# Diagonal pieces of causal maxima: five of eight masked on VectorE, the maxima's splits moved to GpSimd, one signal per slot, another table of slots

## The chip, the cores and the metric

The kernel runs on one core of a Trainium2 chip (trn2). The metric is the device time of one execution in microseconds (us). Engines are named as in the profile: PE is TensorE (PEld its weight loads), DVE is VectorE, ACT is ScalarE, POOL is GpSimd, SP is SyncE, whose queue (SPq) issues the DMAs.

## The reference, cut to what matters

```python
# x: (2, 1024, 512) float32; 32 heads of 16, so scale = 16 ** -0.5
xn = _layernorm(x)
qkv = clip(einsum('bsd,ed->bse', xn, w_qkv), -8, 8)
q, k, v = split(qkv, 3);  q = layer_norm(q, q_ln_w, q_ln_b);  k = layer_norm(k, k_ln_w, k_ln_b)
scores = einsum('bqhd,bkhd->bhqk', q, k) * scale
scores = where(rel <= 0, scores + slopes[:, None, None] * rel, -inf)      # rel = key - query, ALiBi
attn = einsum('bhqk,bkhd->bqhd', softmax(scores), v).reshape(B, S, D)
s = einsum('bsd,ed->bse', attn, w_out)
g = silu(xn @ W.T + bias + lora(xn))
out = x + s * g
```

The change touches only the causal mask on the way to the softmax's maxima: each query row needs the largest of its allowed scores before the exponentials are taken.

## The kernel before

Three stages follow each other. `project_stage` normalises x, makes q, k, v and the gate's input by matmuls, and stores q and k, turned and cut in two float32r parts, in DRAM. `attend_stage` works on 16 quads (4 heads of one batch row each). `combine_stage` projects the result and adds it.

In `attend_stage` scores are computed twice. First come the **maxima**: for each of the 8 query blocks of 128 rows, a matmul pair (two heads at once, on the upper and lower 64 rows of the array) writes scores with the queries on partitions into two PSUM banks, and DVE takes each row's maximum (`tensor_reduce`, L1225) into a column of `top`. The list `MAX` cuts a quad's maxima into 19 slots, numbered k = 0 to 18 here. A slot is one matmul pair, or several narrow ones, and two reductions, so there are 38 reductions in a quad. A piece (p, qb, kc) holds query block qb against the 512 keys of chunk kc. If it lies on the diagonal, its last 128 columns need the causal mask, which PE adds by bfloat16 matmuls of constant tiles (`mask_k`, `mask_q`, L1061) into the same bank: 4 of 128 columns for a slot of one piece. Three slots of several pieces take 4 of 512 columns. Eight slots are single diagonal pieces.

When slot k = 5 (END0) is reduced, DVE cuts the first four columns per head of `top` into two negated float32r parts (`split`, L1236 and L1238). When slot k = 18 (END1) is reduced, it joins the two key chunks by a maximum (L1231) and cuts the other four. PE transposes each result (L1119), ACT copies it (L971), and SP writes it by DMA into rows of `qT`, against rows of ones in `kT`.

Then come the **exponentials**: matmuls with the keys on partitions (L1096), where those rows subtract the maximum, Exp on ACT (L1000, L1002), an `affine_select` on POOL that zeroes what lies above the diagonal (L960), and P·V on PE (L1113). A quad has 12 units u = 0 to 11; units 0 to 7 belong to the current quad, units 8 to 11 to the next.

The order is fixed by hand. A step runs through the units, and `SLOTS` says how many maxima slots of the next quad follow each unit's first and second half; P·V lags by two units. Slot r of a step is k = 5 + r of the next quad up to r = 13, and k = 0 to 4 of the quad after it for r = 14 to 18. r = 19 (`TURN_R`) is the turning of the finished output: 8 transposes (L1132) into two banks, a reciprocal and a multiplication by DVE for each bank (`normalise`, L1245 and L1248). All scores pass through a ring of 7 PSUM banks in program order: before PE writes place i of the ring (`bank_free`) it waits for the engine that reads place i - 7, DVE (`red_done`) or ACT (`exp_done`). PE signals each of a slot's two banks by its own semaphore:

```python
for g in range(2):
    v.wait_ge(red_out[g], slot + 1)
    ...
    v.tensor_reduce(dst, src, AX.X, ALU.max).then_inc(red_done, 1)
```

The rows of c = 0 are transposed by PE at the start of unit 2 and those of c = 1 at the start of unit 9 (`ROWS_U`). POOL's queue in a step is: copy the next quad's v (L940), then the `affine_select` of units 1, 3, 5, 7, 8, 9, 10 and 11, each behind a wait for its exponentials.

## Time and profile before

| | |
|---|---|
| median of 3 runs | 758.82 us (755.79 to 777.14) |
| the profiled execution's own time | 755.87 us |
| its span, first to last instruction | 754.1 us |
| mean granted TensorE clock | 0.975 |
| busy share of the span: PE, DVE, ACT, POOL | 94%, 76%, 57%, 20% |
| projection / opening of the attention / its steps / combination | about 0 to 234 / 234 to 264 / 264 to 698 / 698 to 754 us |

The shares are means over stages with different limits. In the attention's steps the ends of matmuls are modelled, so that PE shows no idle time there even while its weight loads wait; the waits of PEld and of DVE tell more. The chain of waits that ended last reaches back only through the combination, which the change does not touch.

### The profile page before, as it was taken

To read this page: it belongs to the slowest core of one execution; us is meant where nothing else is said; L and a number is where in the kernel's file an instruction comes from. 1 tells how busy PE (TensorE), PEld (TensorE's weight loads), DVE (VectorE), ACT (ScalarE), POOL (GpSimd) and SP (SyncE) were. 2 spreads that over 40 slices of the span, in tenths; PEclk is the share of its full clock that TensorE was granted. 3 is DMA by queue.
4 is the path that set the end of the run, shared out by engine and by line. 5 is a ranking of instruction groups with operands and counts; after the bars stand their busy time and mean duration, and the time that the engine had idled before them with its cause. 6 is when DMAs were issued, how large, how long until landed. Compare 5 with 4: busy or idle time off the path is not lost. (4 is left out here: it accounts for less than half of the span.)

```text
span 754.1 us, 16804 instructions
## 1 busy us (share of the span) xinstructions
PE 712.1 (94%) x5263; PEld 442.0 (59%) x5263; DVE 572.0 (76%) x1089; ACT 427.2 (57%) x902; POOL 152.1 (20%) x247
## 2 busy tenths in 40 slices
PE   3799999999997599999999999999999999998997
PEld 2588888888884254455545455545545444443786
DVE  1666565666656869998998999999899899962675
ACT  3202433333324067877777787787777778777432
POOL 4001212121215021122212112112221211221210
PEclk9799999999999589999999999999999999999999
DMA  9502333232384843462454265256236335100444
GB/s 307 196 14 84 106 105 116 94 126 69 114 144 138 156 81 56 74 95 47 53 95 63 33 95 81 39 71 93 48 50 95 62 39 94 59 3 0 136 159 152
DMA packets 43804, 68.70 MB, mean 91 GB/s; under 512 B 10060, under 2 KB 27676, under 8 KB 43716
## 3 DMA queue, kind: packets, MB, share of 16 engines
q1 hardware_dynamic: 43700, 65.05, 40.7%
q0 software_dynamic: 64, 3.15, 1.0%
q8 instruction: 22, 0.36, 0.2%
q14 instruction: 18, 0.15, 0.1%
HBM read 44.90 MB, written 24.12 MB: 92 GB/s over the span
## 5 line engine op out<-in xcount | busy, mean ns | idle before, releaser
L1225 DVE TENSOR_REDUCE top<-psum 128x1 f32<-128x512 f32 (+3 forms) x608 | 360.8, 656 | 31.8 <-PE psum L1061 14.4
L1000 ACT ACTIVATE prob<-psum 128x512 f32<-128x512 f32 (+1 forms) x512 | 255.9, 583 | 96.3 <-PE psum L1096 95.9
L1113 PE MATMUL psum<-prob,vq 128*32 128x512 f32 (+3 forms) x1536 | 163.6, 498 | 1.9 <-POOL prob L960 1.5
L1075 PE MATMUL psum<-kT,qT 60*128 60x512 f32 (+3 forms) x768 | 155.9, 414 | 5.9 <-DVE top L1225 3.5
L1096 PE MATMUL psum<-qT,kT 63*128 63x512 f32 (+3 forms) x768 | 155.4, 402 | 5.6 <-DMA qT<-mrow 4.1
L1096 PEld LDWEIGHTS psum<-qT,kT 63*128 63x128 f32 x768 | 80.2, 186 | 128.3 <-DVE top L1225 60.8
L960 POOL TENSOR_SCALAR_AFFINE_SELECT prob<-prob 128x512 f32<-128x512 f32 x128 | 81.2, 634 | 358.4 <-ACT prob L1000 245.4
L1075 PEld LDWEIGHTS psum<-kT,qT 60*128 60x128 f32 x768 | 82.3, 193 | 37.2 <-DVE top L1225 10.1
L1061 PE MATMUL psum<-mask_k,mask_q 64*128 64x128 bf16 (+1 forms) x704 | 76.7, 273 | 4.0 <-PEq L509 2.5
L342 POOL TENSOR_TENSOR part<-full,part 128x512 fp32r<-128x512 f32 x32 | 41.3, 1289 | 192.4 <-ACT part L338 192.3
L670 PE MATMUL psum<-wt_hi,xT_hi 128*128 128x512 f32 x256 | 73.1, 407 | 1.3 <-DVE wt_lo L753 1.3
L670 PE MATMUL psum<-wt_hi,xT_lo 128*128 128x512 f32 x256 | 68.9, 391 | 0.0
L670 PE MATMUL psum<-wt_lo,xT_hi 128*128 128x512 f32 x256 | 68.6, 390 | 0.0
L1002 ACT ACTIVATE prob<-psum 128x512 f32<-128x512 f32 (+1 forms) x128 | 56.3, 501 | 2.2 <-PE psum L1096 0.7
L334 ACT ACTIVATE full<-psum,ln 128x256 f32<-128x256 f32 x64 | 32.6, 559 | 43.5 <-PE psum L324 32.4
L670 PEld LDWEIGHTS psum<-wt_lo,xT_hi 128*128 128x128 f32 x256 | 48.1, 188 | 10.6
L670 PEld LDWEIGHTS psum<-wt_hi,xT_lo 128*128 128x128 f32 x256 | 48.1, 188 | 10.3
L1113 PEld LDWEIGHTS psum<-prob,vq 128*32 128x32 f32 x1536 | 30.2, 108 | 39.1 <-issue 19.0
L670 PEld LDWEIGHTS psum<-wt_hi,xT_hi 128*128 128x128 f32 x256 | 44.8, 189 | 8.3 <-DVE wt_lo L753 1.4
L790 DVE TENSOR_SCALAR qk<-psum 128x512 f32<-128x512 f32 x32 | 22.2, 692 | 31.0 <-PE psum L670 31.0
L1061 PEld LDWEIGHTS psum<-mask_k,mask_q 64*128 64x128 bf16 x704 | 26.2, 97 | 26.7 <-issue 17.5
L600 ACT ACTIVATE sd<-mv,eps 128x1 f32<-128x1 f32 x16 | 4.7, 295 | 57.7 <-DVE mv L733 57.7
(96 smaller groups left out, 567.3 us busy)
## 6 DMA issues: line engine op xcount, KB each, us to landing
kT<-k_scratch SPq DMA_DIRECT2D x96, 128.0 KB
qT<-q_scratch SPq DMA_DIRECT2D x96, 128.0 KB
q_scratch<-part SPq DMA_DIRECT2D x32, 256.0 KB, 2.2
k_scratch<-part SPq DMA_DIRECT2D x32, 256.0 KB, 2.2
xt<-_attn_hidden_states_dram SPq DMA_DIRECT2D x16, 256.0 KB, 2.7
xc<-_attn_hidden_states_dram SPq DMA_DIRECT2D x16, 256.0 KB, 2.7
out_dram<-y SPq DMA_DIRECT2D x16, 256.0 KB, 2.0
z_all<-in_L_attn_w_qkv_dram SPq DMA_DIRECT2D x2, 1024.0 KB, 6.8
```

The source lines that it names most:

```text
L334: act.activation(self.full[par][:, x, :], self.qk_bank[par][:, x * 2 * P:(x + 1) * 2 * P], ACT.Identity, bias=self.ln[:, 2 * i + 1, c:c + ...
L342: pool.tensor_tensor(self.part[1][par][:, :, :], self.full[par][:, :, :], self.part[0][par][:, :, :].bitcast(F32), ALU.subtract).then_inc( ...
L670: mm = pe.matmul(out_bank[which], a[t % 2][:, c, :], w[:, c, wcols], start=(j == 0 and c == 0), stop=(j == 2 and c == DC - 1))
L790: v.tensor_scalar(pair[:, i, t % 2, :], out_bank[i], -CLIP, CLIP, ALU.max, ALU.min).then_inc(qk_clip, 1)
L960: pool.affine_select(out=prob[u % NPROB][:, :, 0:P], in_=prob[u % NPROB][:, :, 0:P], compare_op=ALU.is_ge, fill=0.0, base=0, pattern=[[0, ...
L1000: act.activation(prob[u % NPROB][:, 2 * j + g, 0:w], src[:, 0:w], ACT.Exp).then_inc(exp_done, 1)
L1002: act.activation(prob[u % NPROB][:, g:QH:2, 0:w], src[:, 0:2 * w].rearrange("r (p w) -> r p w", p=2), ACT.Exp).then_inc(exp_done, 1)
L1061: return pe.matmul(dst, mask_q[j][rows, P * g:P * (g + 1)], src, start=start, stop=stop)
L1075: mm = pe.matmul(banks[g][:, x * w:(x + 1) * w], qT[s][rows, p, qb * P:(qb + 1) * P], kT[s][rows, p, kc * CW:kc * CW + w], start=not sever ...
L1096: mm = pe.matmul(ring[(at + g) % RING][:, k * w:(k + 1) * w], kT[s][rows, p, kb * P:(kb + 1) * P], qT[s][rows, p, q0:q0 + w], start=True, ...
L1113: mm = pe.matmul(out_t[32 * h:32 * h + 32, q0 - CW * c:q0 - CW * c + w], vq[s][:, kb, h, :], prob[u % NPROB][:, h, 0:w], start=(u == first ...
L1225: v.tensor_reduce(dst, src, AX.X, ALU.max).then_inc(red_done, 1)
```

## The change

1. **Masks.** Five of the eight single diagonal slots (list `ADDED`: k = 4, 5, 14, 17, 18; 14 is 384 columns wide, the others 512) lose their mask matmuls. DVE handles their banks by `tensor_tensor_reduce`: it adds a constant tile `causal` in SBUF (0 below the diagonal, -1e30 above), writes the sum back to PSUM over the scores, and writes the maximum to `top`. Its wait is taken by a separate `sem_inc` ahead of the pair.
2. **Splits.** POOL makes the parts by a copy and a subtraction, not negated (the rows of ones become minus ones). DVE keeps the join, into a new tile `top1`. POOL's waits for this stand ahead of the `affine_select` of unit 1 (c = 0) and of unit 8 (c = 1). DVE gets waits on POOL's and its own results (`m_cols`, `m_joined`).
3. **One signal per slot.** PE signals after the last matmul of a slot, and DVE waits once. `normalise` takes one reciprocal over both banks, so it waits for all 8 transposes.
4. **Slots.** Unit 5 gets (0, 3) for (0, 2), unit 6 (0, 1) for (1, 1), unit 7 (1, 1) for (0, 2), unit 8 (0, 2) for (0, 1), and unit 9 (1, 0) for (2, 0). So k = 17 comes after the first half of unit 7, and k = 1 moves ahead of unit 9's transpose of rows.
5. **Set-up.** POOL makes `causal` once (a memset and an `affine_select`) early in the projection.

```diff
+ADDED = [(0, 3), (1, 3), (1, 6), (0, 7), (1, 7)]
+
+
+def added(pieces):
+    p, qb, kc = pieces[0]
+    return len(pieces) == 1 and kc == qb // 4 and (p, qb) in ADDED
...
-SLOTS = [(1, 1), (0, 1), (1, 1), (0, 1), (1, 1), (0, 2), (1, 1), (0, 2), (0, 1), (2, 0), (2, 0), (1, 0)]
+SLOTS = [(1, 1), (0, 1), (1, 1), (0, 1), (1, 1), (0, 3), (0, 1), (1, 1), (0, 2), (1, 0), (2, 0), (1, 0)]
...
+                pool.memset(causal[:, :], 0.0).then_inc(causal_set, 1)
+                pool.wait_ge(causal_set, 1)
+                pool.affine_select(out=causal[:, :], in_=causal[:, :], compare_op=ALU.is_ge, fill=MASKED, base=CW - P,
+                                   pattern=[[-1, CW]], channel_multiplier=1).then_inc(causal_set, 1)
+                pool.memset(ones[:, :], -1.0).then_inc(quad_in.ones_set, 1)
...
+                def split(c, quad):
+
+                    m = top1[:, :, :, :] if c else top[:, :, :, 0:4]
+                    hi, lo = (mcol[c][:, :, :, x, :] for x in range(2))
+                    pool.tensor_copy(hi, m).then_inc(m_high, 1)
+                    pool.wait_ge(m_high, 2 * quad + c + 1)
+                    pool.tensor_tensor(lo, m, hi.bitcast(F32), ALU.subtract).then_inc(m_cols[c], 1)
+
...
+                            pool.wait_ge(red_done, 2 * slot + 2)
+                        else:
+                            pool.wait_ge(m_joined, n + quad + 1)
+                        pool.sem_inc(unit_seen, 1)
+                        split(0 if k == END0 else 1, n + quad)
+
                 def step(n, s, i, left):
...
+                    done = 0
                     for u in range(NU):
+                        if u == NU - 1 or is_diag(u):
+                            here = PLACES if u == NU - 1 else EXP_AT[u, unit_pairs(u) - 1]
+                            splits(n, left, done, here)
+                            done = here
...
-                    w, n, diag = piece_cols(qb, kc), len(pieces), kc == qb // 4
+                    w, n, diag = piece_cols(qb, kc), len(pieces), kc == qb // 4 and not added(pieces)
...
-                            if x == n - 1 and (several or not diag):
-                                mm.then_inc(red_out[g], 1)
...
-                                if j == 1:
-                                    mm.then_inc(red_out[g], 1)
+                    mm.then_inc(red_out, 1)
...
+                    v.wait_ge(red_out, slot + 1)
+                    diag = added(pieces)
+                    if diag:
+                        v.sem_inc(slot_seen, 1)
                     for g in range(2):
-                        v.wait_ge(red_out[g], slot + 1)
-                        src = banks[g][:, 0:n * w]
+                        src = psum[:, (at + g) % RING, 0:n * w]
+                        if diag:
+                            v.tensor_tensor_reduce(src, src, causal[:, CW - w:CW], 1.0, MASKED, ALU.add, ALU.max,
+                                                   top[:, g, p, e:e + 1]).then_inc(red_done, 1)
...
+                def join(quad, slots):
 
                     v.wait_ge(red_done, 2 * slots)
-                     .then_inc(m_cols[c], 1)
-
-                def normalise(n, slot, banks):
+                    if not isinstance(quad, int) or quad:
+                        v.wait_ge(m_cols[1], quad)
+                    v.tensor_tensor(top1[:, :, :, :], top[:, :, :, 4:8], top[:, :, :, 8:12], ALU.max).then_inc(m_joined, 1)
+
+                def normalise(n, slot, at):
+                    v.wait_ge(red_out, slot + 1)
+                    o = psum[:, at % RING:at % RING + 2, :].rearrange("p c (b h x) -> p (c b) h x", b=4, h=QH)
+                    v.reciprocal(inv[:, :, :], o[:, :, :, HD]).then_inc(inv_done, 1)
+                    v.wait_ge(inv_done, n + 1)
+                    dst = attn[:, bass.ds(n, 1), :, :].rearrange("p a b (h d) -> p (a b) h d", h=QH)
                     for c in range(2):
-                        v.wait_ge(red_out[c], slot + 1)
-                        o = banks[c].rearrange("p (b h x) -> p b h x", b=4, h=QH)
-                        v.reciprocal(inv[:, 4 * c:4 * c + 4, :], o[:, :, :, HD]).then_inc(inv_done, 1)
-                        v.wait_ge(inv_done, 2 * n + c + 1)
-                        dst = attn[:, bass.ds(n, 1), 4 * c:4 * c + 4, :].rearrange("p a b (h d) -> p (a b) h d", h=QH)
-                        v.tensor_tensor(dst, o[:, :, :, 0:HD], inv[:, 4 * c:4 * c + 4, :].unsqueeze(3).broadcast_to([P, 4, QH, HD]),
+                        b = slice(4 * c, 4 * c + 4)
+                        v.tensor_tensor(dst[:, b, :, :], o[:, b, :, 0:HD], inv[:, b, :].unsqueeze(3).broadcast_to([P, 4, QH, HD]),
                                         ALU.mult).then_inc(red_done, 1)
...
+                    if k == 0 and (not isinstance(quad, int) or quad):
+                        v.wait_ge(m_cols[0], quad)
+                        v.wait_ge(m_joined, quad)
+                    maxima(slot, at, MAX[k])
                     if k == END1:
-                        split(1, 3 * quad + 1, slot + 1)
+                        join(quad, slot + 1)
...
```

## Rows read from the trace of the kernel before

**Rows 1.** One step's window: length, then busy of PE, PEld, DVE, ACT, POOL; clock, DMA.

```profile
401.99:428.92 26.93, 26.93 (x248) 13.60 (x248) 24.66 (x48) 20.25 (x45) 5.63 (x9) 1.00 0.49 67
```

**Rows 2.** Window that holds the last step, same columns.

```profile
650.00:700.00 50.00, 44.23 (x366) 19.78 (x365) 26.96 (x54) 37.89 (x80) 11.32 (x19) 1.00 0.05 16
```

**Rows 3.** PEld's waits over ten steps (320 to 590): us, times, longest.

```profile
PEld psum L1096 <- DVE top L1225: 41.8, 60, 0.8
PEld psum L1096 <- ACT prob L1000: 18.9, 30, 0.8
```

**Rows 4.** DVE's waits over the same ten steps.

```profile
DVE top L1225 <- PE psum L1061: 7.3, 20, 0.5
DVE inv L1245 <- PE psum L1132: 3.9, 10, 0.4
DVE top L1225 <- PE psum L1075: 2.5, 10, 0.3
```

**Rows 5.** PE at the first exponentials.

```profile
263.64 1.22 PE L1096 MATMUL psum<-qT,kT 63*128 63x512 f32 x4 [4.15 <-DMA qT<-mrow]
```

**Rows 6.** DVE's last operation of the opening.

```profile
261.60 0.18 DVE L1238 SCALAR_TENSOR_TENSOR mcol<-top,mcol 128x16 fp32r<-128x16 f32 x1
```

**Rows 7.** DVE over one step: start us, us, engine, line, operation.

```profile
409.79 1.29 DVE L1225 TENSOR_REDUCE top<-psum 128x1 f32<-128x512 f32 x2 [0.20 <-PE psum L1061]
411.11 0.17 DVE L1236 TENSOR_SCALAR mcol<-top 128x16 fp32r<-128x16 f32 x1
411.32 0.18 DVE L1238 SCALAR_TENSOR_TENSOR mcol<-top,mcol 128x16 fp32r<-128x16 f32 x1
411.42 13.40 DVE L1225 TENSOR_REDUCE top<-psum 128x1 f32<-128x512 f32 x22
425.34 2.48 DVE L1225 TENSOR_REDUCE top<-psum 128x1 f32<-128x512 f32 x4 [0.52 <-PE psum L1061]
427.86 0.17 DVE L1231 TENSOR_TENSOR top<-top 128x16 f32<-128x16 f32 x1
...
428.28 0.18 DVE L1238 SCALAR_TENSOR_TENSOR mcol<-top,mcol 128x16 fp32r<-128x16 f32 x1
428.70 0.69 DVE L1225 TENSOR_REDUCE top<-psum 128x4 f32<-128x512 f32 x1 [0.24 <-PE psum L1075]
```

**Rows 8.** DVE at the turning of the output.

```profile
434.93 0.26 DVE L1245 RECIPROCAL inv<-psum 128x16 f32<-128x16 f32 x1 [0.39 <-PE psum L1132]
...
435.68 0.25 DVE L1245 RECIPROCAL inv<-psum 128x16 f32<-128x16 f32 x1
436.07 0.42 DVE L1248 TENSOR_TENSOR v_all<-psum,inv 128x256 f32 x1
```

**Rows 9.** PE's eight transposes there.

```profile
434.23 1.09 PE L1132 MATMUL psum<-ident,oT 128*128 128x128 f32 x8
```

**Rows 10.** DVE: two subtractions of a PSUM and an SBUF input.

```profile
678.05 1.28 DVE L1289 TENSOR_TENSOR qT<-psum,kT 128x512 fp32r<-128x512 f32 x2
```

**Rows 11.** Small operations of DVE that follow without a wait.

```profile
36.52 0.23 DVE L772 TENSOR_SCALAR ln<-psum 128x8 f32<-128x8 f32 x2
```

**Rows 12.** PE around slot k = 17 and the rows' transpose.

```profile
424.77 0.40 PE L1075 MATMUL psum<-kT,qT 60*128 60x512 f32 x2
425.02 0.29 PE L1061 MATMUL psum<-mask_k,mask_q 64*128 64x128 bf16 x4
425.11 0.47 PE L1075 MATMUL psum<-kT,qT 60*128 60x512 f32 x2
...
428.60 0.28 PE L1119 MATMUL psum<-ident,mcol 128*32 128x128 f32 x1
```

**Rows 13.** POOL at the two splits, and its copy.

```profile
409.78 0.61 POOL L940 COPY vq<-v_all 128x512 f32 x1
...
429.10 0.63 POOL L960 TENSOR_SCALAR_AFFINE_SELECT prob<-prob 128x512 f32<-128x512 f32 x1 [1.97 <-ACT prob L1000]
```

**Rows 14.** The sums of two SBUF tiles in the combination, min/median/max ns.

```profile
L1415 DVE TENSOR_TENSOR y<-prod,xc x16: 691/1044/1104, 703.3 to 750.9; 128x512 f32<-128x512 f32 x16
```

More of the change, by code:

```diff
@@ L425, in load_rows, with project_stage @@
                     .then_inc(self.ones_in, 16)
-def project_stage(nc, sem, bank, turner, quad_in, v_all, z_all, ident, mask_q, mask_k, qT0, kT0, ones,
+def project_stage(nc, sem, bank, turner, quad_in, v_all, z_all, ident, mask_q, mask_k, causal, qT0, kT0, ones,
                   x_in, w_qkv, q_w, q_b, k_w, k_b, lora_a, lora_b, ffn_w, ffn_bias, lora_w):
@@ L944, in _, with splits @@
                     turner.gpsimd(pool, *turner.last_pair(k))
+                def split(c, quad):
[4 more added lines that the diff above has]
+                    pool.tensor_tensor(lo, m, hi.bitcast(F32), ALU.subtract).then_inc(m_cols[c], 1)
+                def splits(n, left, before, after):
+                    for r in range(NRED):
+                        if r == TURN_R or not has_slot(left, r) or not before <= RED_AT[r] < after:
+                            continue
+                        quad, k = slot_at(r)
+                        if left == LAST or k not in (END0, END1):
+                            continue
+                        slot = red_base(n, left) + count(left, "red", RED_AT[r]) // 2
+                        if k == END0:
+                            pool.wait_ge(red_done, 2 * slot + 2)
[3 more added lines that the diff above has]
+                        split(0 if k == END0 else 1, n + quad)
                 def step(n, s, i, left):
@@ L1225, in maxima @@
                         v.tensor_reduce(dst, src, AX.X, ALU.max).then_inc(red_done, 1)
-                def split(c, chain, slots):
+                def join(quad, slots):
                     v.wait_ge(red_done, 2 * slots)
-                    if c == 1:
-                        v.tensor_tensor(top[:, :, :, 4:8], top[:, :, :, 4:8], top[:, :, :, 8:12], ALU.max).then_inc(m_chain, 1)
-                        chain += 1
-                        v.wait_ge(m_chain, chain)
-                    m = top[:, :, :, 4 * c:4 * c + 4]
-                    hi, lo = (mcol[c][:, :, :, x, :] for x in range(2))
-                    v.tensor_scalar(hi, m, -1.0, None, ALU.mult).then_inc(m_chain, 1)
-                    v.wait_ge(m_chain, chain + 1)
-                    v.scalar_tensor_tensor(out=lo, in0=m, scalar=-1.0, in1=hi.bitcast(F32), op0=ALU.mult, op1=ALU.subtract)\
-                     .then_inc(m_cols[c], 1)
```

52 lines of the change are left out of this document (27 added, 25 removed).

## The prediction

> **What bounds the kernel now.** I read the busy time by stage first. The attention's steps take most of the time, and only they and the opening before them change. One step lasts 26.93 us, and DVE is busy 24.66 us of it; ACT has 20.25, POOL 5.63, PE's weight loads 13.60 [rows 1]. Around the last step, where no maxima are left from 670 on, DVE falls to 26.96 us of 50 and is no bound [rows 2]. PE's own 26.93 is modelled, so I read the waits. PE's weight loads of the exponentials wait 41.8 us in ten steps for a bank that a reduction holds, and 18.9 us for one that ACT holds [rows 3]. DVE waits for PE only 7.3 + 3.9 + 2.5 = 13.7 us in the same ten steps [rows 4], 1.37 us a step. So DVE is the engine at its limit and PE the one that is held back, though DVE still starves a little. The time of a step is DVE's work (24.66), its own chain gaps (26.93 - 24.66 - 1.37 = 0.90) and its starvation (1.37).
>
> The opening doesn't count. The first exponentials start at 263.64, held 4.15 us by the DMA of the maxima's rows [rows 5], while DVE's last operation of the opening ends at 261.60 + 0.18 = 261.78 [rows 6]. So 1.86 us of slack hides what DVE gains or loses there, but not a later DMA. From 263.64 to the last transpose of rows near 670 there are 15 steps, and a step's change counts 15 times.
>
> **The change part by part, per step.** Reductions of 512 columns follow each other every (2.48 - 0.69) / 3 = 0.60 us [rows 7]; I call that the spacing.
>
> Split of c = 0 leaves DVE. Two reductions from 409.79 on would let the next start at 410.99; it starts at 411.42 behind the two small operations [rows 7]. Gain 0.43.
>
> Split of c = 1 shrinks to the join. Four reductions from 425.34 end their spacings at 427.74. The third small operation is at 428.28 and a reduction can follow 0.10 later (as 411.42 follows 411.32), so it costs 0.64 [rows 7]. The join still starts 0.12 late (427.86). The next slot, k = 0, now waits for it: 0.21 more, the distance of two small operations that wait for each other (411.11 to 411.32) [rows 7]. At least one of these waits stands alone ahead of its instruction. What that costs I take from the reciprocal: it ends at 435.68 + 0.25 = 435.93, and the product behind its lone wait starts at 436.07, 0.14 later [rows 8], against 0.03 between 411.11 + 0.17 = 411.28 and 411.32 [rows 7]: 0.11 more. The join costs 0.12 + 0.21 + 0.11 = 0.44. Gain 0.20.
>
> `normalise` loses one reciprocal and its wait, 436.07 - 435.68 = 0.39 [rows 8]. It now waits for all eight transposes, which come in 1.09 us [rows 9], so the second four come about 0.44 later than the first, and at this place DVE starves in every one of the ten steps (10 times, 3.9 us) [rows 4]. Net 0, within 0.2 either way.
>
> The masks on DVE: ten reductions a step become add-and-maximum. The stream should cost as much as before. A tensor_tensor from PSUM and SBUF follows its like at (1.28 - 0.69) = 0.59 [rows 10], the reduction's spacing. Not shown are the write to PSUM and the reading out of the maximum behind the stream, x us an instruction. From below x = 0: a reduction gives its result within its spacing. From above, for a small operation that must wait for the stream: its 0.12 late start and 0.10 to the next (427.86 against 427.74; 411.32 to 411.42) [rows 7], about 0.21. A small operation that doesn't wait follows its like 0.07 us later (two in 0.23, about 0.16 long each) [rows 11]. The read-out is nearest to that one, since it comes from the same engine in order and needs nobody's signal; I take 0.08. Cost 0.8, ends 0 and 2.1.
>
> The Trainium skill, "VectorE: DVE Perf Modes", section "Two Vector instructions with no wait between them", says that an op which also writes out its accumulator is two instructions. That speaks for an x above zero; the sum above has it already, and no row here shows such a pair.
>
> DVE's starvation. The largest wait of a step is 0.52 at 425.34, ahead of k = 17 [rows 7]: both last slots came in unit 7's second half. The new table puts k = 17 ahead of the preceding P·V, so I count this wait gone. The wait of 0.20 at 409.79, ahead of k = 5 [rows 7], loses its mask: the signal came with the masks' end at 425.02 + 0.29 = 425.31 in the like slot, instead of with the matmul's at 424.77 + 0.40 = 425.17 [rows 12]: 0.14 gained. Unit 6 now has one slot only, but three slots, six reductions or about 3 us of DVE work, stand ahead of it. PE saves 0.1 to 0.2 a slot (the next pair starts 0.34 after 424.77 [rows 12]), worth 0.5 to 1.0 a step. As PE is held by DVE anyway [rows 3], nearly all of it falls into waits; it shortens DVE's remaining ones, most at the turning behind k = 4, by 0.1. One signal per slot costs nothing where both matmuls start together, and a lone wait ahead of the new instruction costs 0.11 in the one or two slots where DVE starves. Together 0.52 + 0.14 + 0.1 - 0.06 for new gaps = 0.7 gained, 0.1 lost.
>
> POOL. Two small operations for each split and its own hop between them. For c = 1 POOL is idle for 1.97 us up to 429.10 [rows 13], which covers the place at 427.9. For c = 0 its copy ends at 409.78 + 0.61 = 410.39 [rows 13], before k = 5 is reduced at 411.08 [rows 7]. So POOL costs nothing by itself. The parts come perhaps 0.3 us later than from DVE. For c = 1 PE took them at 428.60 [rows 12], just behind the split's end at 428.46 [rows 7]; now slot k = 1 stands between, which covers that. If it didn't, PE would wait 0.3. `affine_select` queued behind POOL's new waits serves P·V two units later, so it has room. The set-up of `causal` is over in the projection, where POOL idles.
>
> Sum per step: -0.43 - 0.20 + 0 - 0.7 + 0.1 + 0.8 = -0.43. Times 15: -6.5 us. The profiled execution took 755.87 us, so 749.4, and I forecast **749 us**. That execution is the fastest of those shown; the median of the three is 0.4% above it. Break-even is at x = 0.12.
>
> **The rivals.**
>
> A, slower: the read-out must wait for the stream to drain. Place: DVE, ten times a step; it decides from x = 0.12 on. At x = 0.21 the step changes by -1.23 + 2.1 = +0.87, +13 us: 769. For it: every dependent pair in the trace shows such a gap (0.12 and 0.21) [rows 7]. Against: this pair needs no semaphore.
>
> B, more relief: with x at 0 to 0.07 and DVE's waits nearly gone (1.37 less 0.2), the step gains 0.43 + 0.20 + 1.1 - 0.1 - 0.3 (x = 0.03) = 1.33, or 20 us: 736. For it: DVE is the bound, PE and ACT have room [rows 1, 3]. Against: the waits at the turning get the longer wait for both banks.
>
> C, half rate: the two-input stream with a result takes two passes an element. Ten instructions of about 0.5 us more are +5, less 1.23: +3.8 a step, +57 us: 812. Against it: tensor_tensor runs at full rate from PSUM and SBUF, and even with both inputs in SBUF its shortest takes 691 ns [rows 10, 14].
>
> The Trainium skill, "Vector Engine (DVE) Microarchitecture Reference", section "Points that are easy to get wrong", states that a two-source op of this shape halves its throughput when neither source is bfloat16 and both lie in SBUF, as no port is left for the accumulator. Here one source is PSUM, so by its wording the rule doesn't apply; if it did, C's time would be the result.
>
> D, nothing moves: the rows' parts from POOL come late and PE waits before unit 9 or unit 2 in each step, 0.3 to 0.5 us, which takes DVE's gain back: 755.
>
> **How the numbers follow.** Forecast 0.50 (743 to 757), A 0.17 (757 to 778: it reaches past its 769 if the lone waits cost more), B 0.20 (732 to 743), C 0.06, D 0.07 (753 to 758). The range 736 to 772 leaves out C, the top of A and the lower third of B, together 0.17. Within 2%, about what a measurement of this kernel can tell from no change, is 743.6 to 774.0 around the median. Faster: B and the forecast's lower edge, 0.23. Slower: C and the last of A, 0.10. Same: 0.67.
>
> **What the profile would show.** A step near 26.5 us, with DVE's split operations gone and one join left. The distance between two add-and-maximum instructions of 512 columns is 0.60 + x: 0.68 if I am right, 0.81 for A, over 1.1 for C. DVE's wait ahead of k = 17 is gone, the one at the turning is about 0.8 instead of 0.39, and PE's 128-column masks are 12 a step instead of 32. The transpose of rows waits for POOL if D holds. The prediction fails by x, or if the new table opens a wait in unit 6 or 8 as long as the one it closes.

## The result, and the profile after

The changed kernel takes 753.32 us (median of 20 runs, 750.02 to 756.88), the kernel before 764.13 (20 runs, 754.36 to 783.11). The ratio is 0.9924, interval 0.9895 to 0.9953: 0.76% less, about 5.7 us, where the sum gave 6.5. All ratios leave out runs more than 1.5% above the fastest of their kernel, so this one is nearer to 1 than the quotient of the two medians. The number forecast, 749, missed, and the terms behind it missed by more, as the experiments show. The profiled execution took 754.59 us against 755.87, with a span of 752.8 and a clock of 0.972.

I measure a **step** as the distance between two transposes of the rows of c = 1 by PE (L1119 before, L1165 after), and give the first step of a profile and the median of the other 14. Before: 27.64 and 26.91 us. After: 31.09 and 26.54. So the 14 later steps give 376.25 - 370.59 = 5.7 us back, and the first one takes 3.45 of it. Behind the last of these transposes the kernel after needs 752.8 - 667.81 = 85.0 us and the one before 754.1 - 670.31 = 83.8, another 1.2 us lost. These two executions therefore differ by 1.3 us only; that the 14 steps and the ratio both come to 5.7 us is chance.

One step of the kernel after and the window that holds the last one; the columns are those of [rows 1], and the lines answer to [rows 1, 2]:

```profile
402.39:428.92 26.53, 26.43 (x232) 13.09 (x228) 24.10 (x52) 20.28 (x46) 6.47 (x14) 1.00 0.49 68
...
650.00:700.00 50.00, 42.32 (x336) 19.62 (x333) 24.60 (x53) 37.35 (x78) 10.79 (x20) 1.00 0.04 11
```

DVE's waits over ten steps (323.57 to 588.98), for [rows 4]:

```profile
DVE top L1278 <- PE psum L1124: 8.1, 11, 0.7
DVE inv L1290 <- PE psum L1178: 5.7, 10, 0.6
DVE psum L1269 <- PE psum L1124: 4.1, 10, 0.4
DVE top L1278 <- PE psum L1110: 3.2, 17, 0.2
```

They are 21.1 us, 2.11 a step, where they were 1.37. DVE's time without waits fell from 26.93 - 1.37 = 25.56 to 26.54 - 2.11 = 24.43 us, by 1.13, and two thirds of that came back as waiting. That is not what one expects of the engine that is the bound; the probe p1 below tests it. PEld's waits over the same steps, for [rows 3], are no smaller for DVE's banks (50.2 against 41.8):

```profile
PEld psum L1142 <- DVE top L1278: 33.4, 50, 0.8
PEld psum L1142 <- DVE top L1269: 16.8, 20, 0.8
PEld psum L1142 <- ACT prob L1049: 16.6, 30, 0.8
...
PEld psum L1165 <- POOL mcol L972: 2.4, 10, 0.2
```

DVE around slots k = 17 and 18, for [rows 7]. Every add-and-maximum is two operations now, the stream and a reading of the accumulator:

```profile
425.55 0.69 DVE L1269 CUSTOM_DVE_ANT_0 psum<-psum,causal 128x512 f32<-128x512 f32 x1
426.15 0.14 DVE L1269 DVE_READ_ACCUMULATOR2_ANT top<- 128x1 f32 x1
426.15 0.73 DVE L1269 CUSTOM_DVE_ANT_0 psum<-psum,causal 128x512 f32<-128x512 f32 x1
426.80 0.14 DVE L1269 DVE_READ_ACCUMULATOR2_ANT top<- 128x1 f32 x1
426.85 0.70 DVE L1269 CUSTOM_DVE_ANT_0 psum<-psum,causal 128x512 f32<-128x512 f32 x1
...
428.12 0.14 DVE L1269 DVE_READ_ACCUMULATOR2_ANT top<- 128x1 f32 x1
428.29 0.17 DVE L1285 TENSOR_TENSOR top<-top 128x16 f32<-128x16 f32 x1
429.21 3.42 DVE L1278 TENSOR_REDUCE top<-psum 128x4 f32<-128x512 f32 x6 [0.74 <-PE psum L1124]
```

A pair takes 426.85 - 425.55 = 1.30 us, where two reductions took 1.20. The wait ahead of k = 17 is gone; behind the join there is one of 0.74 instead of 0.24. The spacing is 0.65 us, so x is 0.05.

The turning of the output, for [rows 8]:

```profile
409.20 0.36 DVE L1290 RECIPROCAL inv<-psum 128x32 f32<-128x32 f32 x1 [0.57 <-PE psum L1178]
409.70 0.76 DVE L1295 TENSOR_TENSOR v_all<-psum,inv 128x256 f32 x2
410.87 0.70 DVE L1269 CUSTOM_DVE_ANT_0 psum<-psum,causal 128x512 f32<-128x512 f32 x1 [0.41 <-PE psum L1124]
```

POOL's parts of c = 1, and PE's masks in the page's costliest groups (384 where there were 704):

```profile
428.64 0.20 POOL L970 CAST mcol<-top 128x16 fp32r<-128x16 f32 x1 [0.29 <-DVE top L1285]
428.92 0.22 POOL L972 TENSOR_TENSOR mcol<-top,mcol 128x16 fp32r<-128x16 f32 x1
```

```profile
L1110 PE MATMUL psum<-mask_k,mask_q 64*128 64x512 bf16 (+1 forms) x384 | 50.5, 316 | 2.1 <-PEq L522 1.2 <-DVE top L1278 0.9
```

PE in the first step, and a window whose clock is the last column but two:

```profile
290.87 0.90 PE L1142 MATMUL psum<-qT,kT 63*128 63x512 f32 x2 [2.35 <-DMA qT<-mrow]
```

```profile
290.00:295.00 5.00, 4.13 (x18) 1.39 (x18) 0.30 (x3) 1.69 (x4) 0.62 (x3) 0.57 0.00 0
```

The exponentials wait 2.35 us for the maxima's rows, and then PE runs at a granted clock of 0.57 in the mean, so part of the time on the lower level of 1.2 GHz.

### The profile page after: what moved, and what is told of

It reads as the page before. It is cut to its first block and busy times, and to the rows that moved or that the text cites. A ratio compares the mean times of both kernels' runs of the same rounds, so it can differ in the third digit from the quotient of the medians.

```text
span 752.8 us, 16441 instructions
## 1 busy us (share of the span) xinstructions
PE 705.0 (94%) x4943; PEld 434.5 (58%) x4943; DVE 561.8 (75%) x1169; ACT 428.1 (57%) x902; POOL 166.5 (22%) x313
## 5 line engine op out<-in xcount | busy, mean ns | idle before, releaser
L1278 DVE TENSOR_REDUCE top<-psum 128x1 f32<-128x512 f32 (+3 forms) x448 | 266.8, 656 | 32.2 <-PE psum L1124 23.7
L1124 PE MATMUL psum<-kT,qT 60*128 60x512 f32 (+3 forms) x768 | 160.8, 411 | 6.2 <-DVE top L1269 2.6
L1142 PE MATMUL psum<-qT,kT 63*128 63x512 f32 (+3 forms) x768 | 147.1, 404 | 10.0 <-DMA qT<-mrow 5.7
L1142 PEld LDWEIGHTS psum<-qT,kT 63*128 63x128 f32 x768 | 76.1, 186 | 137.8 <-DVE top L1278 49.5
L1124 PEld LDWEIGHTS psum<-kT,qT 60*128 60x128 f32 x768 | 89.6, 194 | 40.3 <-issue 8.3
L1269 DVE CUSTOM_DVE_ANT_0 psum<-psum,causal 128x512 f32<-128x512 f32 (+1 forms) x160 | 102.6, 687 | 8.6 <-PE psum L1124 8.6
L346 ACT ACTIVATE full<-psum,ln 128x256 f32<-128x256 f32 x64 | 32.6, 559 | 44.5 <-PE psum L336 33.4
L1110 PE MATMUL psum<-mask_k,mask_q 64*128 64x512 bf16 (+1 forms) x384 | 50.5, 316 | 2.1 <-PEq L522 1.2
```

The lines of the kernel that those rows point to most:

```text
L1110: return pe.matmul(dst, mask_q[j][rows, P * g:P * (g + 1)], src, start=start, stop=stop)
L1124: mm = pe.matmul(banks[g][:, x * w:(x + 1) * w], qT[s][rows, p, qb * P:(qb + 1) * P], kT[s][rows, p, kc * CW:kc * CW + w], start=not sever ...
L1142: mm = pe.matmul(ring[(at + g) % RING][:, k * w:(k + 1) * w], kT[s][rows, p, kb * P:(kb + 1) * P], qT[s][rows, p, q0:q0 + w], start=True, ...
L1269: v.tensor_tensor_reduce(src, src, causal[:, CW - w:CW], 1.0, MASKED, ALU.add, ALU.max, top[:, g, p, e:e + 1]).then_inc(red_done, 1)
```

## Experiments

Steps are as defined above. The ratios are to the kernel before.

### The parts of the change

`f3_splits_signal_only`: the kernel after with `ADDED = []` and the old `SLOTS`.

```diff
-ADDED = [(0, 3), (1, 3), (1, 6), (0, 7), (1, 7)]
+ADDED = []
```

> The changed kernel with the list of added pieces empty (all masks on PE again) and the old table of slots: what is left of the change is the splits on GpSimd, the join, one signal per slot and one reciprocal. The prediction's theory, DVE is the bound: its work falls by 0.43 + 0.20 a step and the turning is even, so the step goes from 26.92 to about 26.3 us. Theory ring: DVE's work falls by about 1 us, but DVE and PE hold each other through the seven banks, so that half or more of it comes back as DVE's wait for PE: step 26.5 to 26.8, DVE's waits 1.8 or more a step against 1.37.

`f4_after_old_slots`: the old `SLOTS` alone.

```diff
-SLOTS = [(1, 1), (0, 1), (1, 1), (0, 1), (1, 1), (0, 3), (0, 1), (1, 1), (0, 2), (1, 0), (2, 0), (1, 0)]
+SLOTS = [(1, 1), (0, 1), (1, 1), (0, 1), (1, 1), (0, 2), (1, 1), (0, 2), (0, 1), (2, 0), (2, 0), (1, 0)]
```

> The changed kernel with the old table of slots. The prediction counted 0.52 us a step for the wait ahead of k = 17 that the new table closes, so the step would be 26.54 + 0.5 = 27.0. Theory ring: the new table only moved the wait (now 0.73 ahead of k = 0), so the step is 26.5 to 26.7 with the old one too; with POOL's later parts PE may also wait ahead of the transpose of the c = 1 rows, by up to 0.5, as only one slot stands between.

`f5_masks_on_pe`: `ADDED = []` alone, with the new table.

> The changed kernel with all masks on PE again (list of added pieces empty), new table kept. Together with the runs with the old table (27.03 with masks on PE, 26.98 with five on DVE) it separates table and masks. Theory table: the table alone gives the gain, step 26.5 to 26.6, as the masks' move was worth 0.05 with the old table. Rival, theory masks: with the new table DVE's and PE's waits are elsewhere and the move matters, step 26.75 or more (the prediction's terms: moving the masks costs DVE 0.3 at the measured price and shortens waits by 0.24, even).

`g1_signal_only`: the kernel before with one signal per slot and one reciprocal.

```diff
-                        v.wait_ge(red_out[g], slot + 1)
+                    v.wait_ge(red_out, slot + 1)
```

> The kernel before with one part of the change: one signal per slot and one reciprocal for both banks at the turning; splits on DVE, masks on PE, old table. The three parts splits, signal and reciprocal together made the step 27.03 us against 26.91. Theory signal: DVE starting its first reduction only when both banks are signalled, and the turning only when all eight transposes are done, costs more than the reciprocal saves: step 27.0 to 27.3, DVE's waits at the turning 0.8 instead of 0.39. Rival, theory splits: it is the splits that cost, and this kernel's step is 26.9 or less.

`g3_pool_splits_only`: the kernel before with POOL's `split` and DVE's `join`.

```diff
-                    if k == END0:
-                        split(0, 3 * quad, slot + 1)
...
-                        split(1, 3 * quad + 1, slot + 1)
+                        join(quad, slot + 1)
```

> The kernel before with the other part alone: splits on GpSimd and the join on DVE; two signals per slot, two reciprocals, masks on PE, old table. Theory signal: the 0.6 us of DVE's work that leaves are gained at least in part, step 26.3 to 26.7. Rival, theory splits: the parts come from GpSimd later than from DVE, PE waits for them ahead of the transpose of the c = 1 rows (0.3 to 0.5 us a step, seen as idle time before that transpose), and what DVE gains is lost to k = 0 behind it: step 26.9 to 27.2.

| kernel | splits on POOL | one signal | masks on DVE | new table | time, ratio | median step |
|---|---|---|---|---|---|---|
| before | | | | | 764.13 | 26.91 |
| g3 | x | | | | 758.34, 0.9997 [0.9945, 1.0048] | 26.76 |
| g1 | | x | | | 775.6, none given | 27.23 |
| f3 | x | x | | | 767.03, 1.0155 [1.0102, 1.0207] | 27.03 |
| f4 | x | x | x | | 759.89, 1.0035 [1.0013, 1.0056] | 26.98 |
| f5 | x | x | | x | 768.49, 1.0162 [1.0117, 1.0206] | 27.06 |
| after | x | x | x | x | 753.32, 0.9924 [0.9895, 0.9953] | 26.54 |

(The four runs of g1 lie between 762.73 and 780.07 us, too far apart for a ratio; apart from three long steps its steps agree among themselves. Each step is read from one profile.) The splits on POOL are worth 0.15 us a step, not 0.63. One signal with one reciprocal costs 0.32, not nothing: DVE's wait ahead of the reciprocal doubles, from 3.9 us in ten steps [rows 4] to 8.2. The masks alone (f3 to f4) give 0.05, the table alone (f3 to f5) -0.03, and the two together 0.49. They work only as a pair. Of the forecasts, g1's theory signal came true, f5's rival (masks) too, and f4 came at the 27.0 of the prediction's own term. f3 missed both of its forecasts (26.3, and 26.5 to 26.8), and g3 lies between its two. The times of g1, g3, f3 and f5 are also longer than their steps say; that is told below.

### Which engine bounds a step

`p1_half_reductions`: plain one-piece reductions read every second column. It leaves half of those scores out of the maxima.

```diff
+                            src = src[:, 0:w:2]
```

> A probe: the changed kernel in which the plain reductions of one piece read every second column only, so half of those scores are left out of the maxima. It takes 14 reductions of 512 and 6 of 384 columns to half their length, 14 x 0.27 + 6 x 0.20 = 5.0 us of DVE's work a step, and touches nothing else. Theory DVE (the prediction's): DVE is the engine at its limit, so the step falls by most of it until PE or ACT is the bound, to 24 us or less. Rival, theory ring: PE is near its own limit too, and order and banks hold the two together; the step stays above 25 us and DVE's waits for PE grow from 2.1 to over 5 us.

Measured: 749.97 us (one run), median step 26.41. Ten steps of it, then DVE's waits and PEld's for DVE's banks there:

```profile
320.46:584.55 264.09, 264.09 (x2263) 126.72 (x2261) 191.06 (x521) 202.85 (x440) 64.98 (x131) 1.00 0.46 69
```

```profile
DVE top L1279 <- PE psum L1124: 38.5, 61, 0.9
DVE top L1279 <- PE psum L1110: 14.4, 20, 0.8
DVE inv L1291 <- PE psum L1178: 9.8, 10, 1.0
DVE psum L1269 <- PE psum L1124: 7.5, 20, 0.4
```

```profile
PEld psum L1142 <- DVE top L1279: 37.7, 50, 0.8
...
PEld psum L1142 <- DVE top L1269: 8.4, 10, 0.8
```

DVE is busy 191 of 264 us instead of 241 (columns as in [rows 1]), 5.0 us a step less, and the step falls by 0.13. DVE's waits grow to 70.2 us in ten steps, as the rival had it (over 5 a step). This decides it: DVE's amount of work is not the bound. PEld's waits for DVE's banks, on which the prediction built, hardly change: 37.7 + 8.4 = 46.1 us, against 50.2 in the kernel after.

`p3_pairs_twice`: ten slots do their matmul pair twice, 20 matmuls of 512 columns a step more on PE.

```diff
+                            if n == 1 and (kc == 0 and qb >= 4 or qb == 7):
+                                pe.matmul(banks[g][:, x * w:(x + 1) * w], qT[s][rows, p, qb * P:(qb + 1) * P],
+                                          kT[s][rows, p, kc * CW:kc * CW + w], start=True, stop=True)
```

> The kernel after, with the matmul pair of ten slots done twice into the same banks (the eight plain slots with the first 512 keys and the slots of the last queries), so 20 matmuls of 512 columns more on TensorE a step, about 0.22 us of its time each for two that overlap by halves of the array, some 2.2 to 4.4 us; nothing is added on VectorE. Theory P (TensorE is the bound or as close to it as VectorE): the median step grows from 26.54 us by 1.8 us or more, to 28.4 or above, and VectorE's waits grow by as much. Theory Q (VectorE is the bound, as the prediction had it, and TensorE waits for banks): the step stays under 27.1 and TensorE's waits shrink. By the way it gives TensorE as many instructions a step as the kernel before: if its loop's turns then show steps 5 to 8 us longer, the count of TensorE's instructions is what makes these; if not, something else is.

Measured: 777.84 us (one run), median step 28.20, ten steps of 282.13:

```profile
323.66:605.79 282.13, 282.13 (x2463) 141.77 (x2461) 245.08 (x521) 207.57 (x440) 64.72 (x131) 1.00 0.44 64
```

The step grows by 1.66 us. That is 0.2 short of theory P's 28.4, and far from theory Q's 27.1. It is three quarters of the 2.2 us that the 20 matmuls were given at least, by the expectation's estimate of 0.22 us a pair. (PE's busy row is full here and nearly full in the kernel after, so its growth only repeats the step's.) DVE's waits grow by 1.0 us a step, not by as much as the step. So most of what is put on PE shows, and what is taken from DVE hardly at all. That PE's work alone sets the step is not shown by this: p1's PE row is full at 26.41 us a step, and c1 below does the same number of matmuls in 26.21; and the masks taken from PE gave 0.05 with the old table (f3 to f4).

### The first step

`f1_after_rows_first`, `f2_before_rows_first`: in the kernel after and in the one before, SP issues the rows' transfers of c = 0 ahead of the load of the next quad's queries.

```diff
-                    if 2 <= left < FIRST:
-
-                        sp.wait_ge(exp_done, exp_base(n, left) + 1)
-                        sp.sem_inc(seen, 1)
-                        quad_in.load(sp, n + 2, new, qT[new], 0)
...
+                        if c == 0 and 2 <= left < FIRST:
+                            sp.wait_ge(exp_done, exp_base(n, left) + 1)
+                            sp.sem_inc(seen, 1)
+                            quad_in.load(sp, n + 2, new, qT[new], 0)
```

> The changed kernel, with SP's queue reordered in every step: the DMAs of the c = 0 rows are issued ahead of the load of the q part two quads on, instead of behind it. Theory DMA: the changed kernel loses its first step (31.09 us between the first two transposes of c = 1 rows, against 27.64 before and 26.54 in later steps) because those rows come by DMA at a fixed time, PE waits 2.35 us for them, and the granted clock then is at half for 6.8 us; with the rows issued about 5 us earlier that wait goes, the first step is below 27.5, and the time is 3 to 4 us below the changed kernel's (ratio to the kernel before 0.985 to 0.990). Rival: the half clock comes from the opening and not from that wait; then the first step stays near 30 and the time at 0.992.

> The kernel before, with the same reordering of SP's queue and nothing else. Theory DMA: before the change PE came to the first exponentials of the second quad just as the rows had landed, so nothing is gained: first step 27.2 to 27.8, ratio 0.998 to 1.002. Rival: the late load of q holds the maxima two quads on (k = 0), steps become longer by 0.1 us or more and the ratio is above 1.003.

f1: 752.96 us, 0.9947 [0.9927, 0.9968], first step 26.89, median 26.55. f2: 757.11, 0.9976 [0.992, 1.0032], 30.50 and 26.91. In f1 the wait in the first step and the lower clock behind it are gone, as expected, but the 3 to 4 us that this was to save did not come: the median time is the same as after's. PE has the lower clock for 3.4 us at 667 instead, behind the last measured step. In f2, where there was nothing to mend, the first step was longer, not shorter. Its trace shows PE's clock at 0.50 from 264 to 277 us, inside that step; in the kernel before it is 0.50 from 266 to 270 and 1.00 from 270 to 294. Why the opening's lower clock lasts longer in one execution than in another is open, and it makes a first step read from a single profile a weak measure.

### Two signals again

`c1_two_signals`: the kernel after with the signals and reciprocals of before.

```diff
-                    v.wait_ge(red_out, slot + 1)
...
+                        v.wait_ge(red_out[g], slot + 1)
```

> The kernel after, with two signals for each slot (one for each bank) and two reciprocals restored; masks, splits, join and the new table as after. Theory P (every engine of a step is close to its limit and what the single signal costs is what it cost in the kernel before, where it took the step from 26.91 to 27.23 us): the median step falls from 26.54 to about 26.2 us, 15 steps give 4 to 5 us, time near 749, ratio to the kernel before 0.985 to 0.989; VectorE's waits fall from 2.1 us a step to about 1.5, the wait ahead of the reciprocal (0.6 us each) to under 0.2. Theory Q (what bounds the step is TensorE's own sequence, and the single signal costs only where VectorE is short of time, which it is less of with the splits on GpSimd): the step stays at 26.5 or above, ratio 0.991 to 0.995, although VectorE's waits fall.

Measured: 747.53 us (747.21 to 748.01, 4 runs), 0.9842 [0.978, 0.9904], median step 26.21: theory P, its step to 0.01 and its time 1.5 us better than forecast. DVE's waits are 12.3 us in ten steps. The turning there:

```profile
405.32 0.26 DVE L1295 RECIPROCAL inv<-psum 128x16 f32<-128x16 f32 x1
405.73 0.42 DVE L1298 TENSOR_TENSOR v_all<-psum,inv 128x256 f32 x1
406.07 0.25 DVE L1295 RECIPROCAL inv<-psum 128x16 f32<-128x16 f32 x1
406.46 0.42 DVE L1298 TENSOR_TENSOR v_all<-psum,inv 128x256 f32 x1
407.09 0.70 DVE L1273 CUSTOM_DVE_ANT_0 psum<-psum,causal 128x512 f32<-128x512 f32 x1 [0.20 <-PE psum L1124]
```

`c4_one_reciprocal`: c1, but one reciprocal for both banks.

```diff
+                    v.wait_ge(red_out[0], slot + 1)
+                    v.wait_ge(red_out[1], slot + 1)
...
-                        v.reciprocal(inv[:, 4 * c:4 * c + 4, :], o[:, :, :, HD]).then_inc(inv_done, 1)
+                    v.reciprocal(inv[:, :, :], o[:, :, :, HD]).then_inc(inv_done, 1)
```

> The kernel with two signals for each slot (the run before, step 26.21 us), but with the one reciprocal of 32 columns for both banks, which waits for both signals. It parts the 0.33 us that the two together gave back. Theory R (the reciprocal does it: it waits for the second half of the turned output, 0.57 us, where a reciprocal for each half starts after the first): the step is 26.4 to 26.55 and the wait ahead of the reciprocal is 0.5 to 0.6 us again. Theory S (the signals do it: with one signal for a slot each reduction pair begins when TensorE's second matmul ends, 0.1 to 0.2 us later): the step is 26.15 to 26.3, and the wait ahead of the reciprocal costs only what VectorE saves by doing one reciprocal less.

Measured: 752.33 us, 0.9911 [0.9871, 0.995], median step 26.55: theory R. The whole 0.33 us is the one reciprocal's, and the two signals by themselves gave nothing. PEld's three largest waits, 33.4, 16.8 and 16.6 us in ten steps, are the same in c1 as in the kernel after, though c1's step is 0.33 shorter. PE's weight loads show where it goes, for the pair of k = 5 behind the turning:

```profile
410.17 0.18 PEld L1124 LDWEIGHTS psum<-kT,qT 60*128 60x128 f32 x1 [0.21 <-ACT prob L1051]
410.58 0.18 PEld L1124 LDWEIGHTS psum<-kT,qT 60*128 60x128 f32 x1 [0.23 <-DVE v_all L1300]
```

In the ring the turned output has places 80 and 81 of 84, and k = 5 of the next step has 2 and 3, which are 86 and 87. The second needs place 87 - 7 = 80, the first half of the turned output. With one reciprocal its product comes later, and PE waits for it: from the start of the pair of k = 5 to the next P·V it is 0.75 us in the kernel after (409.85 to 410.60), 0.84 in c4 and 0.50 in c1 (406.40 to 406.90). That is 0.25 and 0.34 more than in c1, most or all of the difference. Unlike the waits above, this short one of a weight load does cost time.

### More masks on DVE, and the turns of the loop

`f6_all_eight`, `c2_all_eight_two_signals`: all eight single diagonal pieces, in the kernel after and in c1. `c3_rows_first_too`: c2 with f1's edit. `c5_six_two_signals`: six pieces in c1.

```diff
-ADDED = [(0, 3), (1, 3), (1, 6), (0, 7), (1, 7)]
+ADDED = [(p, q) for p in range(2) for q in (2, 3, 6, 7)]
```

> The kernel after, with the other three single diagonal pieces masked by VectorE too: TensorE loses 12 matmuls of 128 columns a step, VectorE gets three pairs of add-and-maximum in place of three pairs of plain maxima. Theory P (TensorE is near the bound): the step falls from 26.54 by 0.1 to 0.4 us, ratio to the kernel before 0.984 to 0.991. Theory Q (VectorE is the bound, each pair costs it 0.05 to 0.1 more): the step rises by 0.1 to 0.3 us, ratio 0.994 to 0.999.

> The kernel with two signals for each slot, and all eight single diagonal pieces masked by VectorE: the step was 26.21 us with five, and three more took it from 26.54 to 26.44 with one signal. Theory P (TensorE is the bound or close to it): 26.05 to 26.2 us, time 744.5 to 747.5, ratio to the kernel before 0.980 to 0.986. Theory Q (with two signals VectorE, busy 24.3 us of each step, has no room left): the step is at or above 26.25, time 748 or more.

> The kernel above, and SyncE issues the transfers of the first maxima's rows ahead of the next quad's queries. The first step was 28.65 us with two signals and 26.89 where the rows went first. If the late rows cost the time that the profile shows: first step 26.5 to 27, time 1 to 2 us below the kernel above. If what is won there is lost again (the next quad's queries arrive later, or the clock falls elsewhere): within 0.5 us of it.

`i1_twelve_more_incs`: c1 with twelve more semaphore increments a step.

```diff
-                        if diag:
+                        if diag or n == 1 and kc == 0 and qb in (4, 5, 6):
                             v.sem_inc(slot_seen, 1)
```

> The kernel with two signals for each slot and five pieces masked by VectorE (26.21 us a step, 747.5 us), with nothing changed but twelve semaphore increments more a step on VectorE, ahead of plain reductions: its loop body of three steps gets as long, in instructions, as that of the kernel with all eight pieces (36 more), without a change of any other engine's work. Theory L (the length of VectorE's loop body is what stalls it for 4.8 us at each of the loop's turns): three or more steps of 32 us or more, waits of VectorE named issue of 4 us or more, its instruction queue moves 30 packets or more in place of 20, time 764 or more. Theory M (something of the three more masked pieces does it): no step over 27 us after the first, 20 or 21 packets, 747 to 753 us with the increments' own cost of at most 0.4 us a step.

> Two signals for each slot and six pieces masked by VectorE, those of five and the first pair's of the sixth block of queries: 12 instructions more in VectorE's loop body than with five, 24 fewer than with eight. The median step falls by a third of the 0.12 us that three more pieces gave, to 26.15 to 26.2. If the body is still short enough, 746.5 to 748.5 us; if not, long steps at the loop's turns and 763 or more.

| kernel | time, ratio | median step | long steps | q8 | q14 |
|---|---|---|---|---|---|
| before | 764.13 | 26.91 | none | 22 | 18 |
| after | 753.32, 0.9924 | 26.54 | none | 21 | 20 |
| c1 | 747.53, 0.9842 | 26.21 | none | 21 | 20 |
| f6 | 752.93, 0.9907 [0.9843, 0.9972] | 26.44 | none | 21 | 20 |
| p3 | 777.84 | 28.20 | none | 22 | 20 |
| c2 | 768.08, 1.0124 [1.006, 1.0188] | 26.09 | 32.8, 32.8, 33.1 | 21 | 36 |
| c3 | 765.81, 1.0103 [1.0062, 1.0144] | 26.09 | 33.7, 33.3, 31.3 | 21 | 36 |
| i1 | 774.69, 1.0249 [1.0199, 1.0299] | 26.44 | 34.5, 35.1, 34.0 | 21 | 36 |
| c5 | 779.28, 1.0328 [1.0262, 1.0395] | 26.32 | 35.1, 35.7, 36.0 | 48 | 20 |
| g1 | 775.6 | 27.23 | 32.9, 35.2, 34.5 | 49 | 18 |
| g3 | 758.34, 0.9997 | 26.76 | 31.6, 32.8, 31.7 | 49 | 19 |
| f5 | 768.49, 1.0162 | 27.06 | 34.4, 34.6 | 40 | 19 |
| f3 | 767.03, 1.0155 | 27.03 | 31.9 | 31 | 19 |
| f2 | 757.11, 0.9976 | 26.91 | 33.0 | 31 | 18 |

Long steps are those more than 4 us above the median, the first step left out. The last two columns are packets of the two instruction queues in the profile page's list of DMA queues (packets, MB, share), here of c2 and of g1:

```profile
q8 instruction: 21, 0.34, 0.2%
q14 instruction: 36, 0.29, 0.2%
```

```profile
q8 instruction: 49, 0.80, 0.5%
q14 instruction: 18, 0.15, 0.1%
```

Three more masks do lower the median step, from 26.54 to 26.44 and from 26.21 to 26.09, as theory P said. But c2's time is 20 us above theory P's 744.5 to 747.5, though its step is P's: in it every third step, where the loop over three steps turns, is 6.7 us longer, up to the loop's end (c3 the same; its first step is 26.75 against c2's 29.39, and its time 2.3 us less, on the same chip, though the two kernels' runs overlap). DVE waits there for nothing that the profile shows. The first line is c2's wait at such a turn, the second fence that of i1, where only the length of DVE's program was changed, the third PE's in c5:

```profile
361.77 0.70 DVE L1273 CUSTOM_DVE_ANT_0 psum<-psum,causal 128x512 f32<-128x512 f32 x1 [4.84 <-issue]
```

```profile
360.93 0.70 DVE L1273 CUSTOM_DVE_ANT_0 psum<-psum,causal 128x512 f32<-128x512 f32 x1 [5.42 <-issue]
```

```profile
356.80 0.18 PEld L1145 LDWEIGHTS psum<-qT,kT 63*128 63x128 f32 x1 [3.63 <-issue]
```

So i1 is theory L (its increments also cost 26.44 - 26.21 = 0.23 us a step). In every profile with long steps, and in no other, an instruction queue moves more packets: q14 where DVE waits, q8 where PE waits. i1 shows that DVE's length is enough to set it off. Counted as rows of the trace over one turn of the loop (three steps), DVE has 311 in i1, c2 and c3, where q14 moves more, and at most 287 (c5) in all others, where it doesn't. For PE length alone is no rule. With q8 stalls there are 1775 or 1776 rows in g1, g3, f3, f5 and f2 but 1631 in c5; without them 1775 in the kernel before and p3 (one run) and 1655 in c1. c5 lies in its second forecast by its time (763 or more) but not for the reason given, since DVE's body was short enough and PE stalled. Its median step, forecast at 26.15 to 26.2, is 26.32, above c1's 26.21; the cause of that is open.

### The best version

`c6_two_signals_rows_first`: c1 with f1's edit.

> The kernel with two signals for each slot and five pieces masked by VectorE (747.5 us, first step 28.65), and SyncE issues the transfers of the first maxima's rows ahead of the next quad's queries. If the late rows of the first step are in the measured time: first step 26.5 to 27, time 745 to 746.5 us. If the time is lost again elsewhere, as with the kernel after (752.96 against 753.32): 747 to 748.5. The other engines' programs are unchanged, so no long steps at the loop's turns.

Measured: 745.35 us (744.89 to 747.32, 6 runs), 0.9814 [0.9756, 0.9871], first step 26.89, median 26.22. It beats both kernels. Against c1 its median is 2.2 us less, and five of its six runs lie below all of c1's, though on another chip. That this is the 28.65 - 26.89 = 1.8 us of the first step is not shown: the wait of 2.70 us for the rows in c1's first step is gone, but in the profiled execution the opening's lower clock lasts longer (0.50 from 268 to 272.5, where c1 has 1.00 from 266 on), the first step starts at 267.94 instead of 266.26, and it ends at 294.82 against 294.91. The two profiled executions take 747.32 and 747.21 us. It is the version to keep, by its median.

## Why the prediction was wrong

**The step that failed** is the one on which the rest stood: "So DVE is the engine at its limit and PE the one that is held back". It read PEld's waits for banks that DVE holds [rows 3] as PE being held. But these are waits of weight loads, beside matmuls that run: PE is busy 26.93 of 26.93 us in [rows 1]. With 5.0 us less on DVE the step fell by 0.13, and those waits stayed (p1); with 20 more matmuls on PE it grew by 1.66 (p3). DVE counts only at a few places, where PE needs a bank that DVE still has, or the reverse. I set the full row of PE aside as modelled; it proves nothing alone, but it was reason to doubt the reading of the waits.

Term by term, a step:

| term | predicted | measured |
|---|---|---|
| splits off DVE | -0.43 - 0.20 = -0.63 | -0.15 (before to g3) |
| one signal, one reciprocal | 0 | +0.32 (before to g1); of the 0.33 in the kernel after, all is the reciprocal's (c4) |
| masks with their read-out, table, starvation, lone waits | +0.8 - 0.7 + 0.1 = +0.2 | -0.49 (f3 to after) |
| sum | -0.43 | -0.37 |

The terms' errors cancelled, so that the sum came near was luck: 0.48 of gain from the splits didn't come and 0.32 of cost wasn't seen, while the masks and the table did 0.69 better. (The three measured terms add up to -0.32; splits and signal together cost 0.12 and not 0.17.)

**Normalise.** "Net 0, within 0.2 either way" weighed the saved operation on DVE against its longer wait. It didn't ask who waits for the first bank. The ring answers that with one subtraction, and the price was 0.33. The wait there was forecast at 0.8 and is 0.57. The one ahead of k = 5 just behind it, 0.20 before, was to lose 0.14; it is 0.41 after, and 0.20 in c1.

**The read-out.** x = 0.05, below the 0.08 taken and well below the break-even of 0.12 on which rival A stood. The Trainium skill, "VectorE: DVE Perf Modes", section "Two Vector instructions with no wait between them", calls such an op two instructions; the trace agrees, a read of 0.14 us for each. Of it 0.05 shows in the spacing.

**The table.** The wait ahead of k = 17 went (0.52), as forecast, and the pair of masks and table gave 0.49, the table by itself nothing (-0.03). Of what was named as the danger, a wait as long as the one closed, part came: 0.74 behind the join in place of 0.24. That the masks are worth 0.05 alone was not foreseen.

**Rivals.** A and C (x of 0.12 and up, half rate) are refuted by the timeline. B is refuted by p1: even with DVE relieved of 5 us the step stays above 26.4. D has a trace of truth: for c = 1 POOL's parts end at 428.92 + 0.22 = 429.14 and PE transposes only at 429.78, but for c = 0 PE's weight loads wait 2.4 us in ten steps for POOL, the last line of PEld's waits, 0.2 each and beside matmuls that run, short of the 0.3 to 0.5 that D needs.

**Opening.** Its slack held: first exponentials at 262.05 us against 263.64 [rows 5]. What I left out is the step behind it. SP's queue sends the rows behind a load of queries, in both kernels at 283.24. Before, PE came to those exponentials later (290.98) and didn't wait; after, it waited 2.35 us and lost clock. What that is worth in the measured time is not settled: by the medians f1 gained 0.4 us on the kernel after, c3 2.3 on c2, whose runs overlap with its own, and c6 2.2 on c1, on another chip.

**Which time.** The 749 stood against one execution of 755.87 us. The like execution of the kernel after took 754.59 and carries the first step's 3.45 us and the 1.2 us behind the last step; the median is 753.32.

## What to carry to other kernels

Before calling an engine the bound because others wait for it, ask what the waiting engine does meanwhile: long waits of weight loads beside a full row of matmuls held nobody here, and a short one, for the turned output's bank, cost 0.33 us a step. Neither the waits nor the full row decide it; a probe that takes the engine's work away does. When two results are merged into one operation, look up in the ring who needs the first one's buffer, since the saving on the engine can be less than the delay it hands on. And when a loop's body is near what its engine keeps, look at the packets of the instruction queues: a few instructions more can cost more than the change wins (i1).

## What the runs showed of the hardware

**Instruction packets go on at the loop's turn where steps are long.** In the trace of the kernel before, PE's instruction queue moves 22 packets of 16 KB in all and none between 342 and 598 us, while the loop runs. In g1 it moves 49, and they go on through the loop; PE's waits at a turn are up to 4.4 us, and over ten steps of c2 the granted clock is 0.96 in the mean where c1 has 1.00. The Trainium skill, "Runtime: NRT & Kernel Launch", section "Instruction fetch mechanics", gives PE room for 2048 instructions and the other engines for 512, filled in blocks of 16 KiB, and says that a branch to what isn't there must fetch first. PE's loop body has 1775 rows in the kernel before and 1655 after, counted in the traces. An estimate from this and that section's figures: such a body, about seven blocks, takes nearly all of the room, so where it begins in a block may decide. No run here shows that, but it would fit that c5 stalls and p3 doesn't. The same section speaks of a window of two pages; in the trace of the kernel before the loop turns for 256 us with no packet, so by the same estimate more than two blocks are kept on PE.

**It may explain the spread of the kernel before.** Its runs go from 754 to 783 us, those of the kernel after from 750 to 757. f2, with the same program on PE and DVE as before, shows one stalled turn, 6.1 us above the median step. g3 shows three, 15.9 us together; its profiled run took 770.77 us, so about 754.9 without them, and its runs go from 753.84 to 772.68. The kernel before's 20 runs lie in groups too: seven from 754.36 to 758.82, eight from 762.90 to 765.62, and five from 771.35 up. That the later groups are runs with one stalled turn and with more was not seen in a profile and stays open. If they are, the median of the kernel after is only 755.79 - 753.32 = 2.5 us below that of the first group, and the rest of the 5.7 us, and of the 10.8 between the medians, comes from turns that don't stall any more.

**POOL's small operations** are short: 0.20 and 0.22 us for 128x16, and 0.28 from the start of one to that of the next across a semaphore (428.64 to 428.92).
